# Fourteen unread band matmuls a turn into the mix bank, between the steps at the head of chain 1's cross stage

### What is the reference?

```python
x = x + tanh(g_xattn) * cross_attention(layernorm(x), ctx)   # 16 heads, |q - k| <= 64
h = layernorm(x)                                             # the nodes' input, nodes[-1]
for c in range(6):
    q = ew[c, 0] * (nodes[in_q] @ We[eq] + be[eq])           # k and v likewise
    o = mha(q, k, v, Wq[c], Wk[c], Wv[c], Wo[c])             # 8 heads, softmax
    nodes[c] = act_w[c] * o + q
x = x + tanh(g_ffn) * layernorm(nodes[5], ln_g, ln_b)
```

### What was edited?

In TensorE's list F8/10, F4/10 and F2/10 are new: eight, four and two matmuls, of the same form as the band matmuls that start the cross stage's scores. They write `ps_out`, and the next mix (M/10) overwrites it with its own start; nothing reads what they wrote. They wait for the `out_rest` of the mix before, that of chain 0's cross stage. The rest of the change is spelling: numbers of more than one digit in a token, and places of the weight preparation counted without the new steps, so that they stay where they were.

```diff
+NAMES = {..., "F": "fill"}
...
-        S1/10 cross_out/01 T4/10 T5/10 T6/10 S0/10 turn/01 T7/10 v/00 k/01 k/02 T0/10 qh/01 T1/10 T2/10 T3/10 S0/01
+        S1/10 cross_out/01 F8/10 T4/10 F4/10 T5/10 F2/10 T6/10 S0/10 turn/01 T7/10 v/00 k/01 k/02 T0/10 qh/01 T1/10
+        T2/10 T3/10 S0/01 ...
...
+    counted = [n for n, st in enumerate(steps) if st.kind != "fill"] + [len(steps)]
-    for part, place in zip(parts, at):
+    for part, place in zip(parts, (counted[place] for place in at)):
...
+                elif st.kind == "fill":
+                    had = Step("mix", 1 - z, st.stage, 0, st.job)
+                    need(*at("out_taken", had._replace(kind="out_rest")))
+                    for n in range(st.part):
+                        nc.tensor.matmul(ps_out[:], ident_r[:], band_r[:].rearrange("p h k -> p (h k)"),
+                                         start=True, stop=True)
```

More of the change, by code:

```diff
@@ L57 @@
 STAGES = 1 + NODES
-NAMES = {"S": "scores", "X": "soft", "D": "scale", "T": "turn_p", "M": "mix", "R": "out_rest"}
+NAMES = {"S": "scores", "X": "soft", "D": "scale", "T": "turn_p", "M": "mix", "R": "out_rest",
+         "F": "fill"}
 ORDERS = {
     "pe": """
-        S1/10 cross_out/01 T4/10 T5/10 T6/10 S0/10 turn/01 T7/10 v/00 k/01 k/02 T0/10 qh/01 T1/10 T2/10 T3/10 S0/01
[L69 to L78, removed]
@@ new lines @@
+        S1/10 cross_out/01 F8/10 T4/10 F4/10 T5/10 F2/10 T6/10 S0/10 turn/01 T7/10 v/00 k/01 k/02 T0/10 qh/01 T1/10
+        T2/10 T3/10 S0/01 M/10 cross_out/11 T0/01 v/01 turn/11 T1/01 T2/01 k/11 qh/11 T3/01 k/12 M/01 S0/11 edge/02
+        node_out/02 v/11 T0/11 T1/11 qh/02 v/02 T2/11 S0/02 T3/11 k/03 M/11 edge/12 T0/02 node_out/12 T1/02 k/04
+        T2/02 qh/12 k/13 S0/12 T3/02 v/12 M/02 edge/03 node_out/03 T0/12 T1/12 qh/03 T2/12 v/13 T3/12 S0/03 M/12
+        edge/13 node_out/13 k/14 T0/03 T1/03 qh/13 v/03 T2/03 S0/13 T3/03 v/04 M/03 edge/04 node_out/04 T0/13 T1/13
@@ new lines @@
+        qh/04 T2/13 v/05 S0/04 T3/13 k/06 M/13 edge/14 node_out/14 T0/04 T1/04 qh/14 T2/04 v/14 T3/04 S0/14 M/04
+        edge/05 node_out/05 k/05 T0/14 T1/14 qh/05 k/15 T2/14 S0/05 T3/14 v/06 M/14 edge/15 node_out/15 T0/05 T1/05
+        qh/15 v/15 T2/05 S0/15 T3/05 turn/00 edge/06 M/05 T0/15 node_out/06 T1/15 qh/06 T2/15 S0/06 T3/15 k/16 M/15
+        edge/16 node_out/16 T0/06 T1/06 qh/16 T2/06 S0/16 T3/06 edge/07 M/06 keys/00 last_out/07 T0/16 T1/16
+        turn_back/07 q/00 S0/00 T2/16 v/16 T3/16 keys/10 turn/10 T0/00 T1/00 M/16 S1/00 T2/00 edge/17 T3/00
@@ L79 @@
+        last_out/17 T4/00 v/10 T5/00 T6/00 turn_back/17 T7/00 q/10 M/00
     """,
@@ L121, in spell @@
     name, place = token.split("/")
-    kind, part = (name[:-1], int(name[-1])) if name[-1].isdigit() else (name, 0)
+    kind = name.rstrip("0123456789")
+    part = int(name[len(kind):] or 0)
     return Step(NAMES.get(kind, kind), int(place[0]), int(place[1]), part, 0)
```

### What does the profiler show before the change?

One profiled execution on the slowest core, in us unless ns is written; L12 is line 12 of the kernel. 1 busy time (PEld: TensorE's weight loads), 2 busy tenths in 40 slices (PEclk: granted clock), 3 DMA queues, 4 the chain that ended last, 5 costly groups with the idle time before them and its releaser, 6 DMA issues.

```text
span 1617.2 us, 44674 instructions
## 1 busy us (share of the span) xinstructions
PE 1477.7 (91%) x17376; PEld 1337.1 (83%) x17376; DVE 1127.1 (70%) x2598; ACT 1093.5 (68%) x4968; POOL 665.9 (41%) x647
## 2 busy tenths in 40 slices
PE   6889999899988999889998999979998899989996
PEld 5789888799878998789886998879987899878985
DVE  5766577777677767776677766777767776776665
ACT  4656676577766776667776677657776677766774
POOL 2423235434453334533345434544346333453334
PEclk9999999999999999999999999999999999999999
DMA  7323433133322422223322333223332242212320
GB/s 235 131 100 118 144 128 96 46 101 117 119 60 73 132 83 89 73 85 107 119 74 59 119 110 98 84 63 102 102 117 66 60 132 94 81 51 82 104 79 14
DMA packets 54851, 155.47 MB, mean 96 GB/s; under 512 B 6385, under 2 KB 15217, under 8 KB 54641
## 3 DMA queue, kind: packets, MB, share of 16 engines
q1 hardware_dynamic: 54640, 152.63, 29.5%
HBM read 132.68 MB, written 19.92 MB: 94 GB/s over the span
## 4 chain that ended last, share of the span: by engine, by line
PE 58%; ACT 24%; DVE 8%; issue 4%; POOL 4%; SPq 1%; DMA 0%; POOLq 0%; ACTq 0%; DVEq 0%
ACT probs L723 18%; PE ps_proj L909 17%; PE ps_score L1065 8%; PE ps_proj L915 8%; PE ps_out L1092 6%; PE ps_turn L1075 5%; PE ps_proj L924 4%; POOL probs L642 3%; PE ps_score L1075 3%; DVE neg_max L878 3%; PE ps_score L1055 2%; ACT o_t L732 2%; PE ps_proj L929 2%; DVE probs_t L890 2%; ACT node_t L677 2%
## 5 line engine op out<-in xcount | busy, mean ns | idle before, releaser
L642 POOL TENSOR_TENSOR probs<-probs,inv_sum 128x512 f32<-128x512 f32 x512 | 531.1, 1042 | 872.0 <-DVE inv_sum L883 871.8
L723 ACT ACTIVATE probs<-ps_score,neg_max 128x128 f32<-128x128 f32 x2048 | 728.6, 399 | 207.5 <-DVE neg_max L878 206.8
L723 ACT ACTIVATION_READ_ACCUMULATOR probs<-ps_score,neg_max 128x1 f32 x2048 | 488.7, 239 | 0.0
L878 DVE TENSOR_REDUCE neg_max<-ps_score 128x4 f32<-128x512 f32 x512 | 334.7, 678 | 75.6 <-PE ps_score L1065 75.3
L909 PE MATMUL ps_proj<-node_t,w_in 128*128 128x256 f32 x1536 | 226.0, 289 | 10.6 <-ACT node_t L677 4.7
L890 DVE COPY probs_t<-ps_turn 128x512 f32<-128x512 f32 x256 | 174.8, 683 | 66.1 <-PE ps_turn L1075 63.6
L909 PEld LDWEIGHTS ps_proj<-node_t,w_in 128*128 128x128 f32 x1536 | 195.8, 189 | 21.4 <-ACT node_t L677 8.7
L1075 PE MATMUL ps_score<-ident,probs 128*128 128x128 f32 x1024 | 151.8, 279 | 38.6 <-POOL probs L642 36.7
L1075 PE MATMUL ps_turn<-ident,probs 128*128 128x128 f32 x1024 | 163.8, 283 | 19.4 <-DVE probs_t L890 10.9
L890 DVE COPY probs_t<-ps_score 128x512 f32<-128x512 f32 x256 | 169.7, 673 | 15.7 <-PE ps_score L1075 14.7
L883 DVE RECIPROCAL inv_sum<-row_sum 128x4 f32<-128x4 f32 x512 | 87.8, 173 | 120.5 <-ACT probs L723 116.9
(11 more groups left out here) (107 smaller groups left out, 2149.0 us busy)
## 6 DMA issues: line engine op xcount, KB each, us to landing
w_in<-w_in_dram SPq DMA_DIRECT2D x126, 512.0 KB, 4.4
w_out<-w_out_dram SPq DMA_DIRECT2D x84, 512.0 KB, 4.0
w_in_dram<-w_in SPq DMA_DIRECT2D x18, 512.0 KB, 3.6
w_out_dram<-w_out SPq DMA_DIRECT2D x12, 512.0 KB, 4.6
ctx_t<-ctx_t_dram SPq DMA_DIRECT2D x16, 256.0 KB, 4.6
x_in<-x_dram SPq DMA_DIRECT2D x16, 256.0 KB, 2.7
out_dram<-result SPq DMA_DIRECT2D x16, 256.0 KB, 3.3
probs_t<-we_t_dram SPq DMA_DIRECT2D x13, 256.0 KB, 4.1
```

The lines of the kernel that those rows point to most:

```text
L642: nc.gpsimd.tensor_tensor(p, p, bcast(inv_sum[:, u % 4, :], G, SEQ), ALU.mult).then_inc(signal["scaled"], 1)
L723: last = nc.scalar.activation(probs[:, u % PROBS, i, :], ps_score[j][:, i * SEQ:(i + 1) * SEQ], ACT.Exp, bias=neg_max[:, u % 4, i:i + 1], ...
L878: nc.vector.tensor_reduce(neg_max[:, u % 4, :], ps_score[j][:].rearrange("p (i k) -> p i k", i=G), AX_X, ALU.max, negate=True).then_inc(si ...
```

### What were the times without the change?

| what | value |
|---|---|
| time, median of three | 1617.26 us |
| the profiled execution: its time, its span | 1619.36 us, 1617.2 us |
| mean granted TensorE clock | 0.987 |
| busy: TensorE (PE), VectorE (DVE), ScalarE (ACT), GpSimd (POOL) | 91%, 70%, 68%, 41% |
| chain that ended last: PE, ACT, DVE, issue, POOL | 58%, 24%, 8%, 4%, 4% |
| the four band matmuls of a scores step from 474.73 us (L1055) | 1.19 us |

### Did it help?

About level: a run takes 0.15% less time than it did.

The changed kernel takes 1615.18 us (median of 20 runs, 1613.78 to 1617.17) where the kernel before takes 1617.45 us (20 runs, 1616.21 to 1619.85). The ratio is 0.9985, 95% interval 0.9979 to 0.9992: 2.3 us or 0.15% faster, between 1.3 and 3.4 us.

A forecast was written before the change was run, and what follows sets the result against it. TensorE's low clock behind cross_out costs only what exceeds normalize's 20.46 us floor: 2.6 us of excesses less 0.4 for late transposes saves 2.2, about 1.4 against the median; 1615.9 us, range 1613.8 to 1618.0.

The forecast's parts named there:

- little of it counts: Cross_out to next scores: VectorE's normalize, behind GpSimd's rstd, hides most of the dip; 2.6 us lie open over eight turns.
- the fills delay nothing: Transposes behind cross_out: should start at most 0.1 us late beside the fills; some 0.4 us taken off in all.
- the last turn: Cross_out to next scores in the eighth turn: excess over the floor read as about 0.5 us.
- one floor: Cross_out to next scores: 20.46 us although the clock was low, because normalize holds the next turn and copy.
- The sum of the excesses: Cross_out to next scores over eight turns: 0.8, 0, 0, 0, 0.1, 0.4, 0.8 and about 0.5, 2.6 us in all.
- The discount for the median run: Whole kernel: profiled execution 2.1 us above the median, so less loss in the median run; 2.2 us saved becomes about 1.4.
- The way to the other side: Fills end behind the probabilities; two late copies a turn push normalize back 0.5 us in eight turns: 1620.8 us; slower 0.07.

### Why was the prediction right, and which term was off?

- **Main cause.** The gain of 2.3 us is TensorE's clock. Before, TensorE waits 2.08, 0.94 and 0.55 us for GpSimd's probabilities behind cross_out (the output projection of chain 0's cross stage), and the granted clock then falls to 0.50 (1.2 GHz) for part of every turn: four band matmuls take 2.06 instead of 1.17 us. With the fourteen matmuls in the waits the clock stays at 1.00 there, and the mean goes from 0.987 to 0.998. With the first eight alone the kernel took 1615.44 us against 1618.29 (ratio 0.9984) at the same clock of 0.998; with only the later six it took 1617.70 us (ratio 0.9999), and the stretch from cross_out to chain 0's first node scores was longer than in the changed kernel exactly in the four turns in which the clock still fell. The Trainium skill, "TensorE: Matmul & The Clock Gate", section "What's actually happening", names these two levels and says that how busy the array has recently been selects between them; the trace agrees (windows at 0.50 and 1.00, 2.06 against 1.17 us).
- **That little of it counts** was right. The prediction said that VectorE's normalize, behind GpSimd's rstd, holds the next step in most turns, so that a stretch with a short dip is no longer than one without. After the change the stretch takes 20.44 or 20.45 us in four turns in which it took 20.44 to 20.57, and TensorE idles 1.26 us in front of the normalized rows, where it idled 0 to 0.20. With VectorE's list changed so that normalize waits for the scores, the same fills were worth 12.2 us (1668.90 to 1656.73); up to the transposes of the normalized rows that is 11.1 us over the eight turns, of which only 3.7 lay open in the original order. With normalize made earlier instead, they were worth 4.1 us by the medians (1614.26 to 1610.21) and 5.4 us by the stretches, against 3.7 by the stretches in the original order.
- **That the fills delay nothing** was right, and better than forecast: the prediction took off 0.4 us for late transposes, and none is late (3.76, 5.35 and 6.55 us behind cross_out, before 3.75, 5.35 and 6.55). The eight fills took 2.00 us and not 2.3.
- **The term that was off: the last turn.** The prediction worked out one floor (what the stretch takes at the full clock), 20.46 us, and put the last turn's excess over its floor at about 0.5 us, without working out one for that turn, whose 20.11 us lie below 20.46. The excess was 1.63 us: 20.11 us before, 18.48 after. In the last turn there is no next context to split, so GpSimd is idle while VectorE normalizes, and TensorE has no next context to project: the transposes of the normalized rows start 0.98 us earlier than in the other turns, and what follows is 0.98 us shorter. Normalize and the next maximum on VectorE, and GpSimd's next operation (timelines; the first fence is before, the second after):

```profile
1443.72 0.74 DVE L854 TENSOR_SCALAR normed_x<-x,moments,rstd 128x256 f32<-128x256 f32 x2 [0.81 <-POOL rstd L618]
...
1445.96 1.29 DVE L878 TENSOR_REDUCE neg_max<-ps_score 128x4 f32<-128x512 f32 x2 [0.90 <-PE ps_score L1065]
...
1448.79 1.04 POOL L642 TENSOR_TENSOR probs<-probs,inv_sum 128x512 f32<-128x512 f32 x1 [5.11 <-DVE inv_sum L883]
```

```profile
1440.99 0.73 DVE L858 TENSOR_SCALAR normed_x<-x,moments,rstd 128x256 f32<-128x256 f32 x2 [0.81 <-POOL rstd L622]
...
1442.24 1.28 DVE L882 TENSOR_REDUCE neg_max<-ps_score 128x4 f32<-128x512 f32 x2
```

  Normalize's two instructions take 0.73 us there, where they take 1.66 us in the other turns. With normalize that short, VectorE waits 0.90 us for TensorE's slow scores before the change and not at all after it: most of the dip lay open. The sum of the excesses was therefore 3.7 us and not 2.6.
- **The discount for the median run** (the profiled execution lay 2.1 us above it) was needed, and was too small. By the two profiled spans the gain would be 4.3 us, by 20 runs each it is 2.3. The prediction went from 2.2 us in the profiled run to 1.4 in the median run, a discount of 0.8; from the 3.7 us of the stretches to 2.3 it is 1.4. That the forecast (1.4 us, measured 2.3) came this close is in part luck: the loss was put 1.5 us too low, the discount 0.6 us. The profiled run had more of the low clock than the others: its mean granted clock is 0.987, while of 33 other runs of the kernel before 20 have 0.988 (1618.5 us on average) and 13 have 0.989 (1617.6 us). In which turns they differ is not seen, since one execution was traced.
- **The way to the other side**, fills that end behind the probabilities and push normalize back, did not happen here. Something like it did in one turn of the kernel with the later six fills alone: at the low clock four fills took 2.05 us, the next transpose came 1.0 us late, and the stretch took 21.80 us instead of 20.44.

### What carries over to other kernels?

A low clock behind a wait is worth only what no other engine hides: compare the same stretch between a turn with a long dip and one with a short one before counting on it, and look at the first and last turns by themselves. Try the longest wait first, with no more work than fits into it at the full clock; here eight matmuls in the longest wait did what fourteen in three did, though no run tells whether their place or their number did it. When the dip is gone, the next limit (here normalize beside GpSimd) is what to move: the fills and the earlier normalize together took 1610.21 us against 1618.18.

### What did the runs show of the hardware?

- TensorE's granted clock fell to 0.50 in every turn of the kernel before although no wait ahead of the fall was longer than 2.08 us. Eight unread matmuls in that wait kept the granted clock at 1.00 in every turn; six in the two shorter waits behind it (0.94 and 0.55 us) did so in only four of eight turns.
- VectorE's normalize on SBUF data (128x256, two instructions) took 0.73 us with GpSimd idle, 1.66 us beside one GpSimd operation and 2.40 us beside two, and in the two latter cases ended within 0.5 us of the last of them. In the changed kernel a single instruction of this form took from 400 to 1344 ns. This agrees with the Trainium skill, "SBUF — State Buffer", section "Who interferes with whom", by which VectorE in a two-port mode and GpSimd take a shared port pair in turn and the later one blocks fully. The floor that hid most of the dip is probably in part made of this: normalize is 0.9 us longer in each turn but the last. Which mode normalize is in, and which engine held the ports, no run shows.
